# Gathering the edge features in the counting stage and reading them back from DRAM in the attention stage of a four-layer graph kernel

## The chip, the cores and the metric

The kernel runs on one core of a Trainium2 chip. The metric is device time in microseconds (us), the median of several executions. Engines are named as the profile names them: PE is the matrix engine (PEld its weight loads), DVE the vector engine, ACT the scalar engine, POOL the engine that issues indirect DMAs (gathers by a list of indices), SP the queue that issues plain DMAs. A name with q (DVEq, SPq) is that engine's sequencer.

## What is computed

A graph of N = 3125 nodes with 50,000 edges, sorted by destination, goes through four layers, each a graph step and a mixture-of-experts step. Only the first graph step is touched. It is an attention over edges: with h = x·W split into 4 heads of 64,

```python
score(e, head) = leaky(a_src[src[e], head] + b_dst[dst[e], head])      # slope 0.01
weight(e, head) = exp(score - max over the edges of dst)
out[n, head] = sum over edges e with dst[e] = n of weight * h[src[e], head] / sum of weight
x = x + out
```

`dst` is `int(3125 * u**2)` for u uniform, sorted: of the 100 equal chunks of 500 edges, chunk 20·sqrt(j) is the one in which node 128·j is passed. So the first 20 chunks lie in one window of 128 nodes, and later windows are shorter. The counts of edges per pair of nodes (`adj`, and its transpose `adjT`) are needed by the later layers.

## The kernel before

The stages run one after another, with a barrier between them. `attend` runs four: `edge_ranges`, `project_attention` (which writes `feat`, a row of 260 floats for each node: 256 features and 4 scores), `count_edges` and `edge_attention`.

`count_edges` (from L613) goes over 25 strips j of 128 destination nodes (groups g of U = 5), each with 4 windows of 32 nodes. For each tile of 125 edges of a window (a unit) DVE makes two one-hot matrices (`hot_src` L849, `hot_cell` L850, ring of 4) and PE adds their product (L736) to two PSUM banks; ACT copies the banks into a strip (L790, three strips in turn), PE turns it (L717) and ACT copies it into `cnt_sb` (L777, three in turn). For the maximum over the neighbours DVE runs, three strips later, four operations over 3200 columns with two inputs in SBUF (L820, output `junk`). SP stores strip j as soon as it is whole (L695) and then the turned counts of strip j-1 (L688). POOL makes three index tables at the start and is then idle.

`edge_attention` (from L1209) goes over 100 chunks c of 4 tiles. POOL gathers the rows of `feat` by `src`, four indirect DMAs of 125 rows for a chunk, into `got`, a ring of four chunks (L1294); it waits for the message of chunk c-4 (`msg_made`). SP loads the destinations of a chunk, broadcast to 128 partitions (`rows`, L1275, ring of four), and waits for the look-up of chunk c-4 (`looked`). In the turn of chunk c, in this order, DVE compares `rows` of chunk c+2 with the node numbers, once for each window that the chunk touches (`hotT`, L1392), forms the scores of chunk c+1 (`score`, L1395 to L1405: it reduces the look-up and adds the gathered score), multiplies the features of chunk c by the weights (L1422) and compares the edges with the nodes of a window (`hot`, L1429). PE looks up b_dst for chunk c+2 (L1308, closed by a 2-column matmul L1312 whose end is `looked`), and then, for each window of chunk c, adds the messages (L1322, four tiles) and the old sum (L1324, by the identity) in the bank `ag[k]` of that chunk; a 2-column matmul into `scratch` (L1326) marks the chunk as done. ACT takes the exponent (L1351) and copies the bank back to `acc` (L1365, `evicted`). Of the 100 chunks 24 touch two windows. For the second window of such a chunk both `hot` and the first matmul wait until ACT has copied the first window's bank:

```python
e.wait_ge(evicted, p + 1 + 3 * again)   # again = 1 from the second window on
```

The loop is unrolled by four chunks; all engines but POOL run it as a loop on their own sequencer.

Of the kernel before, what the change touches and what calls it, by code (L numbers as in the profile page):

```python
# [87 lines left out]
class Kernel:  # L88
    def __init__(self, nc, inp, out):
# [18 lines left out]
        self.row_a1 = dram("row_a1", [1, NP])  # L108

# [342 lines left out]
ETILES = EDGES // EP  # L452
ROWS = 100
# [159 lines left out]
def count_edges(K):  # L613
# [6 lines left out]
    with Phase(nc, "cnt") as ph:  # L620
# [10 lines left out]
        junk = ph.sb("junk", [P, 2, NP])  # L631
# [13 lines left out]
            ph.sem(n) for n in ("numbered", "seen", "passed", "step", "ready", "zeroed", "row_turned", "asked", "given"))  # L645
        kept = [ph.sem(f"kept{k}") for k in range(U)]
# [23 lines left out]
        with nc.Block() as block:  # L670

            @block.gpsimd
            def _(e):
                approx = dict(allow_small_or_imprecise_dtypes=True)
                e.iota(lanes[:], pattern=[[1, P]], base=0, channel_multiplier=0, **approx).then_inc(numbered, 1)
                e.iota(cells[:].rearrange("p (h t d) -> p h t d", h=2, t=T), pattern=[[DW * DW // 2, 2], [1, T], [DW, DW // 2]], base=0, channel_multiplier=0, **approx).then_inc(numbered, 1)
                e.iota(offset[:], pattern=[[DW * DW, NWIN]], base=0, channel_multiplier=0, **approx).then_inc(numbered, 1)

            @block.sync
            def _(e):  # L680
# [8 lines left out]

                def body(g):  # L690
                    for k in range(U):
                        j = g * U + k
                        e.wait_ge(stripped, 2 * WPT * (j + 1))
                        e.sem_inc(seen, 1)
                        e.dma_start(adj3[:, :, bass.ds(j * P, P)], strip[:, SLOT[k], :, :]).then_inc(laid[k], 16)  # L695
                        if late(j, 1):
                            keep_counts(*ago(g, k, 1))
                turns(e, body)
                keep_counts(G - 1, U - 1)
                for k in range(U):  # L700
                    e.wait_ge(kept[k], 16 * G)
                    e.wait_ge(laid[k], 16 * G)

# [498 lines left out]
CH = 4  # L1202
NCH = ETILES // CH
EC = CH * EP
FW = HEADS * (HD + 1)
WORD = (32, 1024)


def edge_attention(K):  # L1209
# [4 lines left out]
    with Phase(nc, "att") as ph:  # L1214
# [16 lines left out]
        ag = [ph.ps(f"ag{k}") for k in range(4)]  # L1231
        scratch = ph.ps("scratch")
        numbered, tabled, zeroed, x_in, stored, tick, passed = (ph.sem(n) for n in ("numbered", "tabled", "zeroed", "x_in", "stored", "tick", "passed"))
        row_in = [ph.sem(f"row_in{k}") for k in range(4)]
        gathered = [ph.sem(f"gathered{k}") for k in range(4)]
        hotT_made, hotT_used, looked, summed, scored, exp_made, msg_made = (
            ph.sem(n) for n in ("hotT_made", "hotT_used", "looked", "summed", "scored", "exp_made", "msg_made"))
        hot_made, agged, chunk_done, evicted, all_in, step, closing, x_made = (
            ph.sem(n) for n in ("hot_made", "agged", "chunk_done", "evicted", "all_in", "step", "closing", "x_made"))
# [23 lines left out]
        with nc.Block() as block:  # L1263

            @block.sync
            def _(e):
                e.dma_start(x[:], tiles_of(K.xres[0:NP, :])).then_inc(x_in, 16)

                def body(g):
                    for k in range(4):  # L1270
                        c = 4 * g + k
                        if late(c, 4):
                            e.wait_ge(looked, c - 3)
                            e.sem_inc(tick, 1)
                        e.dma_start(rows[:, k, :], bcast(K.dst_row[bass.ds(c, 1), :].rearrange("a n -> (a n)"), P)).then_inc(row_in[k], 16)  # L1275
# [7 lines left out]
            def _(e):  # L1283
# [3 lines left out]
                for c in range(NCH):  # L1287
                    k = c % 4
                    if c >= 4:
                        e.wait_ge(msg_made, c - 3)  # L1290
                        e.sem_inc(tick, 1)
                    for i in range(CH):
                        t = c * CH + i
                        e.indirect_dma_start(got[:, k, i, :], None, K.feat, bass.IndirectOffsetOnAxis(ap=K.src_i[:, t:t + 1], axis=0)).then_inc(gathered[k], 16)  # L1294

            @block.tensor
            def _(e):
                e.sem_inc(hotT_used, 2)

                def look_up(c, k, of_chunk):  # L1300
# [11 lines left out]
                    e.matmul(lk[k % 2][0:EP, 0:2], zero[:, 0:EP], zero[:, 0:2], start=False, stop=True, skip_group_check=True).then_inc(looked, 1)  # L1312

                def gather_sums(c, k, of_chunk):
# [3 lines left out]
                    def pair(w, p, again):  # L1318
                        e.wait_ge(hot_made, p + 1)
                        e.wait_ge(evicted, p + 1 + 3 * again)  # L1320
                        for i in range(CH):
                            e.matmul(ag[k][:, 0:FW], hot[:, k, i, :], msg[:, k, i, :], start=i == 0, stop=False)  # L1322
                        e.wait_ge(evicted, p + 4)
                        e.matmul(ag[k][:, 0:FW], K.ident[:], acc[:, bass.ds(w, 1), :].rearrange("p a f -> p (a f)"), start=False, stop=True).then_inc(agged, 1)  # L1324
                    windows(e, of_chunk, pair)
                    e.matmul(scratch[:, 0:2], zero[:, 0:P], zero[:, 0:2], start=True, stop=True).then_inc(chunk_done, 1)  # L1326
# [17 lines left out]
            def _(e):  # L1344
                e.sem_inc(evicted, 4)

                def exponent(c, k):
                    e.wait_ge(scored, c + 1)
                    if late(c, 4):
                        e.wait_ge(chunk_done, c - 3)  # L1350
# [4 lines left out]
                def body(g):  # L1355
                    word = window_words(e, g)
                    for k in range(4):
# [5 lines left out]
                        def pair(w, p, again):  # L1363
                            e.wait_ge(agged, p + 1)
                            e.copy(acc[:, bass.ds(w, 1), :].rearrange("p a f -> p (a f)"), ag[k][:, 0:FW]).then_inc(evicted, 1)  # L1365
# [7 lines left out]
            def _(e):  # L1373
# [21 lines left out]
                def score(c, k, round_):  # L1395
# [14 lines left out]
                score(0, 0, 0)  # L1410

                def body(g):
                    word = window_words(e, g)
                    for k in range(4):
# [3 lines left out]
                        if not (isinstance(c, int) and c + 1 >= NCH):  # L1418
                            score(c + 1, (k + 1) % 4, g + (k + 1) // 4)
# [834 lines left out]
```

## Time and profile before

| | |
|---|---|
| median of 3 runs | 4498.55 us (4498.23 to 4510.98) |
| the profiled execution | 4496.83 us, of which its span 4495.1 us |
| `count_edges`, about | 142 us to 1073 us of the span |
| `edge_attention`, about | 1073 us to 1778 us of the span |
| busy over the whole span | PE 3132.6 us, DVE 2300.2 us, POOL 1045.8 us, ACT 987.9 us |

The page's busy shares are means over stages with different limits, so they say little here; the two stages that the change touches are read from views of their own stretches. A number in square brackets behind a row is idle time of the engine just before the instruction, and what ended it.

### The profile page before, as it was taken

What the parts mean: (1) busy time and instruction counts of PE and PEld (TensorE: products, weight loads), DVE (VectorE), ACT (ScalarE), POOL (GpSimd) and SP (SyncE); (2) the same over time, 40 slices, a digit from 0 to 9 for tenths busy, and PEclk for the clock granted to TensorE, in tenths of its full rate; (3) what the DMA queues carried; (4) which work ended last, traced back from release to release, by engine and by line L of the source; (5) the groups of instructions that cost most, each with busy time, mean ns of one, the idle gap of its engine ahead of it and who ended that gap; (6) DMA issues with size and microseconds to landing.
All of it is one profiled execution on the core that took longest, in us unless ns stands there. A gap on an engine that the chain in (4) does not pass through costs nothing. (4 is left out here: it accounts for less than half of the span.)

```text
span 4495.1 us, 61433 instructions
## 1 busy us (share of the span) xinstructions
PE 3132.6 (70%) x13212; PEld 2170.7 (48%) x13213; DVE 2300.2 (51%) x4948; ACT 987.9 (22%) x1806; POOL 1045.8 (23%) x825
## 2 busy tenths in 40 slices
PE   3664544443667774799479949999594797796796
PEld 2122222222555553566235546777494464496564
DVE  6567777776444545455643353333435543533543
ACT  0022333332011110122022212222241121242121
POOL 0000000003888873122000002332000254000354
PEclk9566766665788887699899959999896899897898
DMA  2222223333444444511255461221594233397233
GB/s 67 89 73 88 88 88 117 117 117 115 101 101 101 102 97 120 215 30 28 67 196 182 139 265 38 33 33 29 189 318 185 49 58 65 115 330 255 51 58 70
DMA packets 331332, 514.50 MB, mean 114 GB/s; under 512 B 55324, under 2 KB 279648, under 8 KB 322240
## 3 DMA queue, kind: packets, MB, share of 16 engines
q1 hardware_dynamic: 241600, 408.03, 26.3%
q0 software_dynamic: 89600, 104.92, 12.0%
q8 instruction: 58, 0.95, 0.1%
q14 instruction: 74, 0.61, 0.0%
HBM read 357.98 MB, written 160.83 MB: 115 GB/s over the span
## 5 line engine op out<-in xcount | busy, mean ns | idle before, releaser
L2059 PE MATMUL blk_y<-ffn_w,blk_hidT 128*128 x2304 | 537.9, 383 | 28.4 <-DVE blk_hidT L2146 25.0
L1294 POOL DMA_INDIRECT att_got<-feat,edges_src_i x400 | 525.3, 1313 | 135.0 <-issue 112.9
L2005 POOL DMA_INDIRECT blk_xg<-xn,gidx x200 | 195.9, 979 | 1491.5 <-SPq L1991 1413.0
L2038 PE MATMUL blk_h<-ffn_w,blk_xT 128*128 x1152 | 535.4, 600 | 0.8 <-issue 0.8
L736 PE MATMUL cnt_acc<-cnt_hot_cell,cnt_hot_src 125*128 x998 | 314.3, 417 | 308.0 <-DVE cnt_hot_cell L850 254.7
L2059 PEld LDWEIGHTS blk_y<-ffn_w,blk_hidT 128*128 128x128 f32 x2304 | 433.8, 191 | 192.0 <-issue 140.9
L2016 POOL DMA_INDIRECT xres<-blk_y,sidx x200 | 316.9, 1585 | 730.9 <-DVE blk_y L2156 317.3
L1322 PE MATMUL att_ag<-att_msg,att_hot 125*128 125x260 f32 x992 | 330.2, 490 | 168.3 <-DVE att_hot L1429 161.5
L736 PEld LDWEIGHTS cnt_acc<-cnt_hot_cell,cnt_hot_src 125*128 x998 | 103.9, 104 | 520.5 <-issue 486.6
L820 DVE CUSTOM_DVE_ANT_0 cnt_junk<-cnt_a_row,cnt_gone 128x3200 f32<-128x3200 f32 x100 | 343.4, 3488 | 16.6 <-issue 8.2
L2131 DVE TENSOR_TENSOR blk_hid<-blk_h,blk_b 128x512 f32<-128x512 f32 x288 | 195.9, 689 | 282.8 <-PE blk_h L2038 282.4
L1322 PEld LDWEIGHTS att_ag<-att_msg,att_hot 125*128 125x128 f32 x992 | 228.1, 241 | 227.8 <-issue 180.9
L1023 PE MATMUL agg_p<-agg_counts,agg_upper 128*128 128x416 f32 (+1 forms) x800 | 280.0, 350 | 38.0 <-ACT agg_counts L1122 26.9
L2038 PEld LDWEIGHTS blk_h<-ffn_w,blk_xT 128*128 128x128 f32 x1152 | 205.3, 192 | 185.5 <-issue 185.0
L1043 PE MATMUL agg_p<-agg_wgt,agg_feat 128*128 128x384 f32 (+1 forms) x800 | 273.8, 506 | 20.2 <-DVE agg_wgt L1187 15.7
L2153 DVE TENSOR_TENSOR blk_y<-blk_y,ffn_b 128x256 f32<-128x256 f32 x200 | 84.9, 425 | 389.3 <-PE blk_y L2059 333.7
L1023 PE MATMUL agg_p<-agg_counts,agg_lower 128*128 128x416 f32 (+1 forms) x800 | 278.5, 348 | 0.0
L2093 ACT ACTIVATE blk_hid<-blk_hid 128x512 f32<-128x512 f32 x288 | 180.1, 630 | 443.8 <-DVE blk_hid L2131 443.6
L849 DVE TENSOR_SCALAR cnt_hot_src<-cnt_lanes,edges_src_lo 125x128 f16 x499 | 126.9, 254 | 236.8 <-PE cnt_acc L736 132.3
L850 DVE TENSOR_SCALAR cnt_hot_cell<-cnt_cells,cnt_offset,edges_key 125x800 f16 x499 | 241.3, 484 | 0.3 <-issue 0.3
L1043 PEld LDWEIGHTS agg_p<-agg_wgt,agg_feat 128*128 128x128 f32 x800 | 154.0, 193 | 139.3 <-issue 44.0
L1285 POOL IOTA att_mine<- 128x25 f32 x1 | 0.2, 162 | 936.1 <-POOLq L66 936.1
(347 smaller groups left out, 4528.7 us busy)
## 6 DMA issues: line engine op xcount, KB each, us to landing
agg_block<-adj SPq DMA_DIRECT2D x50, 832.0 KB, 4.4
adj<-cnt_strip SPq DMA_DIRECT2D x25, 1600.0 KB, 7.1
adjT<-cnt_counts SPq DMA_DIRECT2D x25, 1600.0 KB, 10.3
agg_block<-adj SPq DMA_DIRECT2D x50, 768.0 KB, 4.1
ffn_w<-in_L_w SPq DMA_DIRECT2D x32, 1024.0 KB, 23.5
agg_block<-adjT SPq DMA_DIRECT2D x25, 832.0 KB, 4.2
agg_feat<-feat SPq DMA_DIRECT2D x150, 128.0 KB, 4.6
agg_block<-adjT SPq DMA_DIRECT2D x25, 768.0 KB, 4.1
```

What stands on the lines that cost most here:

```text
L736: ins = e.matmul(acc[i % 2][h][:, 0:HALF], hot_src[:, at, :].rearrange("p a d -> p (a d)"), hot_cell[:, at, h * HALF:(h + 1) * HALF].rearr ...
L820: e.tensor_tensor_reduce(junk[:, h % 2, :], a_row[:, h, :], gone[:], 1.0, -FAR, ALU.subtract, ALU.max, top_j[:, k, h:h + 1]).then_inc(top_ ...
L850: e.tensor_scalar(hot_cell[:, into, :].rearrange("p a d -> p (a d)"), cells[:], offset[:, bass.ds(w, 1)], K.key[:, bass.ds(t, 1)], ALU.add ...
L1023: ins = e.matmul(ps[4 * i + c][0:M, 0:n], part_[:, s, i * M:(i + 1) * M], counts[:, s, c0:c0 + n], start=isinstance(t, int) and t == 0 and ...
L1043: ins = e.matmul(ps[4 * i + c][0:M, 0:n], feat[:, k, i * M:(i + 1) * M], rhs, start=isinstance(t, int) and t == 0, stop=isinstance(t, int) ...
L1294: e.indirect_dma_start(got[:, k, i, :], None, K.feat, bass.IndirectOffsetOnAxis(ap=K.src_i[:, t:t + 1], axis=0)).then_inc(gathered[k], 16)
L1322: e.matmul(ag[k][:, 0:FW], hot[:, k, i, :], msg[:, k, i, :], start=i == 0, stop=False)
L2005: e.indirect_dma_start(xg[:, b % B4, :], None, K.xn, bass.IndirectOffsetOnAxis(ap=K.gidx[:, b:b + 1], axis=0)).then_inc(gathered[b % B4], 16)
L2016: e.indirect_dma_start(K.xres, bass.IndirectOffsetOnAxis(ap=K.sidx[:, b:b + 1], axis=0), y[:, b % B4, :], None, bounds_check=bound, oob_is ...
L2038: ins = e.matmul(h_ps[f][:, :], xT[:, s, h, :], w1[:, bass.ds(x_, 1), h, f * 512:(f + 1) * 512].rearrange("p a f -> p (a f)"), start=h == ...
L2059: ins = e.matmul(y_ps[s][:, 0:D], hidT[:, s, c, :], w2[:, bass.ds(x_, 1), c, :].rearrange("p a f -> p (a f)"), start=c == 0, stop=c == FC - 1)
L2131: e.tensor_tensor(hid[:, s, f * 512:(f + 1) * 512], h_ps[f][:, :], b1[:, bass.ds(x_, 1), f * 512:(f + 1) * 512].rearrange("p a f -> p (a f ...
```

## The change

The gathers move from `edge_attention` to `count_edges`. There POOL gathers chunk after chunk into a ring of four (`got`), SP stores each chunk to a new DRAM tensor `edge_rows` (one transfer of 125 rows of 4160 bytes), and POOL reuses a place of the ring once its store has landed (`spilled`). SP's stores stand in its queue at fixed places: 12 chunks ahead of strip 0, two ahead of each of strips 1 to 4, four ahead of each later strip. To make room `junk` becomes bf16. In `edge_attention` SP loads each chunk of `edge_rows` with one plain transfer, ahead of the load of `rows`, and both now wait for the message of chunk c-4 where `rows` waited for the look-up of chunk c-4. Beside this the banks of the sums go round by window instead of by chunk, `hot` waits for the matmuls that read it (`hot_used`) instead of the copy by ACT, the first matmul of a window waits for no copy, and the two 2-column matmuls with their semaphores are gone; `score` waits for the last look-up matmul itself.

```diff
# count_edges
-        junk = ph.sb("junk", [P, 2, NP])
+        junk = ph.sb("junk", [P, 2, NP], BF16)
+        got = ph.sb("got", [EP, 4, CH, FW])
# POOL, after the index tables
+                for c in range(NCH):
+                    k = c % 4
+                    if c >= 4:
+                        e.wait_ge(spilled[k], 16 * (c // 4))
+                        e.sem_inc(tick, 1)
+                    for i in range(CH):
+                        t = c * CH + i
+                        e.indirect_dma_start(got[:, k, i, :], None, K.feat, bass.IndirectOffsetOnAxis(ap=K.src_i[:, t:t + 1], axis=0)).then_inc(gathered[k], 16)
# SP
+                def spill(g, n):
+                    e.wait_ge(gathered[n % 4], 16 * CH * (g * (PER_TURN // 4) + n // 4 + 1))
+                    e.sem_inc(seen, 1)
+                    e.dma_start(K.edge_rows[bass.ds(g * PER_TURN + n, 1), :, :].rearrange("a p f -> p (a f)"), got[:, n % 4, :, :].rearrange("p c f -> p (c f)")).then_inc(spilled[n % 4], 16)
...
+                    share = [12, 2, 2, 2, 2] if isinstance(g, int) and g == 0 else [4, 4, 4, 4, 4]
...
+                        for n in range(sum(share[:k]), sum(share[:k + 1])):
+                            spill(g, n)
                         e.wait_ge(stripped, 2 * WPT * (j + 1))
# edge_attention, SP
-                            e.wait_ge(looked, c - 3)
+                            e.wait_ge(msg_made, c - 3)
                             e.sem_inc(tick, 1)
+                        e.dma_start(got[:, k, :, :].rearrange("p c f -> p (c f)"), K.edge_rows[bass.ds(c, 1), :, :].rearrange("a p f -> p (a f)")).then_inc(got_in[k], 16)
                         e.dma_start(rows[:, k, :], ...)
# PE
-                        e.wait_ge(evicted, p + 1 + 3 * again)
+                        slot = bass.ds(p % 4, 1)
+                        into = ag[:, slot, 0:FW].rearrange("p a f -> p (a f)")
                         for i in range(CH):
-                            e.matmul(ag[k][:, 0:FW], hot[:, k, i, :], msg[:, k, i, :], start=i == 0, stop=False)
+                            ins = e.matmul(into, hot[:, k, i, :], msg[:, k, i, :], start=i == 0, stop=False)
+                        ins.then_inc(hot_used, 1)
                         e.wait_ge(evicted, p + 4)
...
-                    e.matmul(lk[k % 2][0:EP, 0:2], ...).then_inc(looked, 1)
-                    e.matmul(scratch[:, 0:2], ...).then_inc(chunk_done, 1)
# DVE
-                    e.wait_ge(looked, c + 1)
+                    e.wait_ge(hotT_used, of_chunk[1] + of_chunk[2] + 2)
...
-                    e.wait_ge(gathered[k], 16 * CH * round_ + 16 * CH)
+                    e.wait_ge(got_in[k], 16 * round_ + 16)
...
-                            e.wait_ge(evicted, p + 1 + 3 * again)
+                            e.wait_ge(hot_used, p + 1 + 3 * again)
```

## Rows read from the trace of the kernel before

**Rows 1.** Costliest groups: line, engine, out<-in, count | busy us, mean ns | idle before.

```profile
L1294 POOL DMA_INDIRECT att_got<-feat,edges_src_i x400 | 525.3, 1313 | 135.0 <-issue 112.9 <-DVE att_msg L1422 22.1
L820 DVE CUSTOM_DVE_ANT_0 cnt_junk<-cnt_a_row,cnt_gone 128x3200 f32<-128x3200 f32 x100 | 343.4, 3488 | 16.6 <-issue 8.2 <-ACT cnt_gone L761 6.2 <-DVE cnt_top_j L820 1.5
L849 DVE TENSOR_SCALAR cnt_hot_src<-cnt_lanes,edges_src_lo 125x128 f16 x499 | 126.9, 254 | 236.8 <-PE cnt_acc L736 132.3 <-issue 104.4
L1326 PE MATMUL att_scratch<-att_zero 128*128 128x2 bf16 x100 | 17.4, 174 | 0.0
```

**Rows 2.** Stretches: length; busy PE, PEld, DVE, ACT, POOL; PE clock, DMA share, GB/s.

```profile
394.00:1022.00 628.00, 292.86 (x1335) 153.82 (x1334) 474.94 (x775) 208.94 (x459) 0.00 (x0) 0.68 0.31 105
1098.00:1446.00 348.00, 238.59 (x1006) 187.01 (x1006) 158.39 (x392) 33.65 (x113) 282.51 (x216) 0.79 0.43 101
```

**Rows 3.** DVE's waits in 1150 to 1250, then 1550 to 1650: total, times, longest.

```profile
DVE att_sa L1402 <- DMA att_got<-feat,edges_src_i: 29.6, 13, 2.8
...
DVE att_hot L1429 <- ACT att_acc L1365: 26.4, 6, 6.5
```

**Rows 4.** Line 1429 alone in a stretch: length, DVE busy, count, clock, DMA.

```profile
1445.90:1747.60 301.70, 41.87 (x61) 0.86 0.40 93
```

**Rows 5.** DVE and PE in order of time: start, us, instruction, idle before.

```profile
1097.54 1.23 DVE L1422 TENSOR_TENSOR att_msg<-att_got,att_msg 125x1024 f32<-125x1024 f32 x1 [0.50 <-ACT att_msg L1351]
...
1445.99 1.22 DVE L1422 TENSOR_TENSOR att_msg<-att_got,att_msg 125x1024 f32<-125x1024 f32 x1
...
1503.81 0.35 DVE L1392 TENSOR_SCALAR att_hotT<-att_rows,att_mine 128x500 f16 x1 [0.60 <-issue]
1504.95 1.22 DVE L1422 TENSOR_TENSOR att_msg<-att_got,att_msg 125x1024 f32<-125x1024 f32 x1
...
1512.04 3.30 PE L1322 MATMUL att_ag<-att_msg,att_hot 125*128 125x260 f32 x8 [1.25 <-DVE att_hot L1429]
1517.01 0.69 DVE L1429 TENSOR_TENSOR att_hot<-att_nodes,edges_dst_col 125x512 f32 x1 [5.53 <-ACT att_acc L1365]
1517.94 2.01 PE L1322 MATMUL att_ag<-att_msg,att_hot 125*128 125x260 f32 x8 [1.76 <-DVE att_hot L1429]
...
1747.65 1.22 DVE L1422 TENSOR_TENSOR att_msg<-att_got,att_msg 125x1024 f32<-125x1024 f32 x1
...
1752.52 2.01 PE L1322 MATMUL att_ag<-att_msg,att_hot 125*128 125x260 f32 x8 [0.37 <-DVE att_hot L1429]
1756.70 2.01 PE L1322 MATMUL att_ag<-att_msg,att_hot 125*128 125x260 f32 x8 [1.73 <-DVE att_hot L1429]
```

**Rows 6.** DMA issues (count, KB each, us to landing), then two short stretches as above.

```profile
att_rows<-dst_row SPq DMA_DIRECT2D x100, 125.0 KB, 3.6
att_x<-xres SPq DMA_DIRECT2D x1, 3200.0 KB, 12.3
...
15.60:17.90 2.30, 0.00 (x0) 0.00 (x0) 0.00 (x0) 0.00 (x0) 0.00 (x0) 1.00 0.56 174
138.20:140.20 2.00, 0.00 (x0) 0.00 (x0) 0.00 (x0) 0.00 (x0) 0.00 (x0) 0.50 0.99 362
```

**Rows 7.** POOL and DVE in order of time: two meetings of a gather with DVE.

```profile
1155.73 1.23 DVE L1422 TENSOR_TENSOR att_msg<-att_got,att_msg 125x1024 f32<-125x1024 f32 x1 [0.58 <-issue]
1155.97 2.07 POOL L1294 DMA_INDIRECT att_got<-feat,edges_src_i  x1 [0.30 <-issue]
...
1518.34 1.21 POOL L1294 DMA_INDIRECT att_got<-feat,edges_src_i  x1 [0.31 <-issue]
1518.87 0.77 DVE L1392 TENSOR_SCALAR att_hotT<-att_rows,att_mine 128x500 f16 x1 [1.16 <-issue]
```

**Rows 8.** DVE in order of time: one unit of the counting stage.

```profile
164.43 0.26 DVE L849 TENSOR_SCALAR cnt_hot_src<-cnt_lanes,edges_src_lo 125x128 f16 x1 [0.28 <-PE cnt_acc L736]
164.60 0.48 DVE L850 TENSOR_SCALAR cnt_hot_cell<-cnt_cells,cnt_offset,edges_key 125x800 f16 x1
```

More of the change, by code:

```diff
@@ L452 @@
 ETILES = EDGES // EP
+CH = 4
+NCH = ETILES // CH
+FW = HEADS * (HD + 1)
 ROWS = 100
@@ L645, in count_edges @@
             ph.sem(n) for n in ("numbered", "seen", "passed", "step", "ready", "zeroed", "row_turned", "asked", "given"))
+        gathered = [ph.sem(f"gathered{k}") for k in range(4)]
+        spilled = [ph.sem(f"spilled{k}") for k in range(4)]
+        tick = ph.sem("tick")
         kept = [ph.sem(f"kept{k}") for k in range(U)]
@@ L702, in _ @@
                     e.wait_ge(laid[k], 16 * G)
+                for k in range(4):
+                    e.wait_ge(spilled[k], 16 * NCH // 4)
             @block.tensor
@@ L1230, in edge_attention @@
         lk = [ph.ps(f"lk{i}") for i in range(2)]
-        ag = [ph.ps(f"ag{k}") for k in range(4)]
-        scratch = ph.ps("scratch")
+        ag = ph.ps("ag", (128, 4, 512))
         numbered, tabled, zeroed, x_in, stored, tick, passed = (ph.sem(n) for n in ("numbered", "tabled", "zeroed", "x_in", "stored", "tick", "passed"))
         row_in = [ph.sem(f"row_in{k}") for k in range(4)]
[L1235 to L1239, printed above, removed]
+        got_in = [ph.sem(f"got_in{k}") for k in range(4)]
+        hotT_made, hotT_used, summed, scored, exp_made, msg_made = (
+            ph.sem(n) for n in ("hotT_made", "hotT_used", "summed", "scored", "exp_made", "msg_made"))
+        hot_made, hot_used, agged, evicted, all_in, step, closing, x_made = (
+            ph.sem(n) for n in ("hot_made", "hot_used", "agged", "evicted", "all_in", "step", "closing", "x_made"))
         PIECES = [(0, 7), (7, 13), (13, 19), (19, 25)]
@@ L1286, in _ @@
                 e.iota(nodes[:], pattern=[[1, NP]], base=-SHIFT, channel_multiplier=0, **approx).then_inc(numbered, 1)
[L1287 to L1294, printed above, removed]
             @block.tensor
@@ L1319, in pair @@
                         e.wait_ge(hot_made, p + 1)
[L1320 removed]
+                        slot = bass.ds(p % 4, 1)
+                        into = ag[:, slot, 0:FW].rearrange("p a f -> p (a f)")
                         for i in range(CH):
[L1322 removed]
+                            ins = e.matmul(into, hot[:, k, i, :], msg[:, k, i, :], start=i == 0, stop=False)
+                        ins.then_inc(hot_used, 1)
                         e.wait_ge(evicted, p + 4)
[L1324 removed]
+                        e.matmul(into, K.ident[:], acc[:, bass.ds(w, 1), :].rearrange("p a f -> p (a f)"), start=False, stop=True).then_inc(agged, 1)
                     windows(e, of_chunk, pair)
[L1326 removed]
                 e.wait_ge(zeroed, 2)
@@ L1364, in pair @@
                             e.wait_ge(agged, p + 1)
[L1365 removed]
+                            e.copy(acc[:, bass.ds(w, 1), :].rearrange("p a f -> p (a f)"), ag[:, bass.ds(p % 4, 1), 0:FW].rearrange("p a f -> p (a f)")).then_inc(evicted, 1)
                         windows(e, of_chunk, pair)
@@ L1393, in compare_rows, with score @@
                     windows(e, of_chunk, pair)
-                def score(c, k, round_):
+                def score(c, k, round_, of_chunk):
                     a = got[:, k, :, D:FW]
                     b = bme[:, k % 2, :].rearrange("p (c v) -> p c v", v=V)
-                    e.wait_ge(looked, c + 1)
+                    e.wait_ge(hotT_used, of_chunk[1] + of_chunk[2] + 2)
+                    e.sem_inc(passed, 1)
                     e.tensor_reduce(bme[:, k % 2, :], lk[k % 2][0:EP, 0:CH * V * 3].rearrange("p (v s) -> p v s", s=3), AX, ALU.add).then_inc(summed, 1)
-                    e.wait_ge(gathered[k], 16 * CH * round_ + 16 * CH)
+                    e.wait_ge(got_in[k], 16 * round_ + 16)
                     e.wait_ge(summed, c + 1)
@@ L1409, in _ @@
                 compare_rows(1, 1, 0, first(1))
-                score(0, 0, 0)
+                score(0, 0, 0, first(0))
                 def body(g):
@@ L1418, in body @@
                         if not (isinstance(c, int) and c + 1 >= NCH):
-                            score(c + 1, (k + 1) % 4, g + (k + 1) // 4)
+                            score(c + 1, (k + 1) % 4, g + (k + 1) // 4, word(k + 1))
                         of_chunk = word(k)
```

10 lines of the change are left out of this document (3 added, 7 removed).

## The prediction

> **What bounds the kernel now.** I read the costliest groups first, then the busy times of single stretches, then DVE's waits inside the attention stage, and last the order of time there. The 400 gathers keep POOL busy for 525.3 us with 135.0 us of gaps between them, 660 us together, which is nearly the whole attention stage [rows 1]. In its first half POOL is busy for 283 of 348 us, DVE only for 158 and PE, at a granted clock of 0.79, for 239 [rows 2]; 81% and gaps of 0.3 us say that POOL issues without a rest. So no chunk can come faster than four gathers, 400 x (1.313 + 0.30) / 100 = 6.45 us. DVE agrees in the first half only: of 100 us there it waits 29.6 us for the gathered rows. In the second half that wait is gone from the head of the list and 26.4 us go to ACT's copy of the bank, the wait of the second window [rows 3]. There the stage already runs at the pace of its compute, and that pace is the floor that the change can reach. Between the messages at 1445.99 and 1747.65 lie 44 chunks [rows 5] with 61 `hot` compares [rows 4], so 27 chunks of one window and 17 of two. From the start times of these 45 messages, the first and last of which stand in the rows, a chunk of one window takes 4.59 us on average and one of two windows 10.46.
>
> In the counting stage POOL does nothing at all, DVE is busy for 475 of 628 us, PE for 293, and the DMA engines for 0.31 [rows 2]. It is the cover for what is moved, and DVE is the engine that sets its pace.
>
> **Attention without the gathers.** The messages run from 1097.54 [rows 5] to 1750.47, the hundredth, 652.9 us and 99 intervals. With the rows there in time these would be 75 chunks of one window at 4.5 us (4.59 less one 2.2 us wait for a gather among the 27) and 24 of two at 10.46: 338 + 251 = 589 us, a gain of 64.
>
> **The second window.** Before, the path from the first window's matmuls to the second's is matmuls, identity matmul, ACT's copy, `hot`, matmuls: 1512.04 to 1517.94, 5.90 us at the low clock, and 1752.52 to 1756.70, 4.18 us at the full one [rows 5]. After, it is matmuls (3.30 or 2.01), `hot` 0.69 and two hand-overs of 0.24 (end of `hot` to start of PE): 4.47 or 3.18. That is 1.43 or 1.00 less; I take 1.25, times 24 = 30 us. The two 2-column matmuls of a chunk (0.17 us for one, the other alike [rows 1]) I cost at nothing: in a chunk of one window PE waits for `hot` at the end anyway (1.25 us in the row at 1512.04). Where PE were last they would give back 0.35 x 99 = 35 us. The added register work (the bank's number on PE and ACT, the sum for `score`'s wait) lies under `hotT`'s 0.35 us on DVE and in PE's wait; uncovered it is about 0.1 us a chunk, 10 us.
>
> **The new wait.** `rows` of chunk c+2 stands behind the load of `got` in SP's queue, and both wait for the message of chunk c-2. DVE asks for `rows` of c+2 before it makes message c. So two chunks take at least one load plus the way from `hotT` to the end of the message, 1503.81 to 1506.17 = 2.36 us [rows 5]. The load: 128 partitions fill the 16 DMA engines (0.99, 362 GB/s, so 22.6 GB/s for one engine), while a transfer of 100 partitions kept 0.56 of 16 busy on average with both ends in it [rows 6]. I read that as ten engines, the largest number up to 16 that divides 100; for 125 partitions that is five. Then 520,000 bytes take 4.6 us. On top comes a fixed part: 3.6 us for the 125 KB of `rows` less 0.35 of transfer is 3.25 us beside the gathers' traffic; 12.3 us for 3200 KB less 9.1 is 3.2 [rows 6]. Without the gathers' traffic I take 2.2, an estimate. Load: 2.2 + 4.6 + 0.4 = 7.2 us (6.4 to 8.3), loop 9.6 for two chunks against 9.0 of compute. Node 128·j is passed at chunk 20·sqrt(j), so the 76 chunks of one window lie in runs (20, then 7, 6, 4 and shorter), which hold 33 such pairs: 33 x 0.6 = 20 us (0 to 55). With all 16 engines the load were 4 us and this term nothing. The Trainium skill (DMA: Bandwidth & Descriptors, "Why a DMA increments its semaphore by 16 and not by 1") states as a general rule that such a transfer runs on the largest number of engines, at most 16, that divides the slowest dimension of both sides; no row shows one of 125 partitions.
>
> Start of the stage: `att_x` (12.3 us [rows 6]) is ahead in the queue, and the first message now needs three loads of 4.95 us behind it: 1074.5 + 12.3 + 14.9 + 1.1 = 1102.8 instead of 1097.5, 5 us more. Attention: 589 - 30 + 20 + 5 = 584 against 653, **a gain of 69 us**.
>
> **The counting stage with the gathers.** Four things can break the cover.
>
> First, DVE holds a gather up. A gather that starts 0.24 us into the two-input L1422 takes 2.07 us instead of 1.21 and ends 1.08 us after that operation [rows 7]. L820 also has two inputs in SBUF and takes 3.49 us four times on end [rows 1], so I let one gather pass per L820. In 394 to 1022 us 80 of them (279 us) pass 80 gathers, and the other 349 us at 1.65 (1.51 and 0.14 for the residue of a running operation) 211: 291 of the 304 that are left after the first 24 chunks. The rest goes into the three last rounds of L820 up to 1067 us. POOL ends near 1075.
>
> Second, a gather holds DVE up. The `hotT` that starts 0.53 us into a gather takes 0.77 us instead of 0.35: it is held until about 0.95 us after the gather's start [rows 7]. A unit has two such operations, 0.17 us apart, in 0.93 us [rows 8]. `hot_src` falls into the 0.42 us with a chance of 0.45 and loses 0.21, `hot_cell` alone with 0.18 and loses 0.34: 0.155 us a gather, 48 us for the 400 - 88 outside L820. Half of it I hide in the slack of the units that wait for PE (236.8 us idle ahead of L849 [rows 1] less 499 x 0.28 [rows 8] = 97 us): +25 us. Bounds 0 and 312 x 0.42 = 131.
>
> Third, SP's queue and the DMA engines. POOL's wait for `spilled` holds up only gathers. SP, blocked by a late chunk, holds back strip j and the counts of j-1, for which ACT waits three strips later; at 30 us a strip a delay of some 45 us is covered, beyond that it counts in full. On the five engines a store takes 4.6 us, 80 x 4.6 = 368 us of 628 (0.59), beside 0.31 and the gathers (at most the 0.43 of the attention stage times 500/628, 0.34) [rows 2]. That is up to 1.24 on these engines, 150 us too much; but the 0.43 counts every gather packet at the time it took beside others, so it is an upper end, and without the gathers the sum is 0.90.
>
> Fourth, L820 with a bf16 output: both inputs stay f32, so 0.
>
> The ends of these paths lie together, so the latest is later than each: near 1100 us, and the last store, strip and counts land behind it. I take **+40 us** (0 to 131).
>
> **Sum.** -69 + 40 = -29 us: 4496.8 - 29 = 4468 for the profiled execution, whose span is 4495.1; the median of the runs is 1.7 us above it, so 4469.
>
> **Rivals.**
> - Slower: gathers hold DVE up more than one `hotT` shows. The point is 69 / 312 = 0.22 us of exposed delay for each gather; at the 0.42 of the row, all exposed, it is +131 - 69: 4559. Against it: half the units have slack. If DVE were held for the whole 1.21 us, it would lose about 0.6 us a gather, 187 us, and the time were 4615. The Trainium skill (SBUF — State Buffer, "Who interferes with whom") has the pair of ports locked for the whole instruction. The 0.77 us row speaks against that length.
> - No change: the stores on five engines and one gather per L820 set the stage, which then ends 80 us later: 4508.
> - Plain transfers spread over 16 engines: no loop term (-20), stores cheap, stage +25: 4496.8 - 89 + 25 = 4433.
> - PE sets the pace of attention. At the low clock a chunk of one window needs 3.30 us for its four tiles [rows 5], a quarter of that for the identity and some 1 us of look-ups, 5.2 us, and one of two about 10: 390 + 240 + 5 = 635, a gain of 18; with +40: 4519. For it: 0.79 in the first half; against it: the clock rose to 0.86 where chunks came faster [rows 4].
>
> **How the numbers follow.** Forecast 0.50, DVE held up 0.15 (0.02 of it at the whole instruction), stores and L820 0.12, 16 engines 0.15, PE 0.08. The range goes from the best sums (attention -95 with +5) to +45 (attention -60 with +105): 4405 to 4545; it leaves 2 in 10. 0.3%, 13.5 us, is about what a measurement can tell from no change. The forecast's own spread puts 0.42 below, 0.05 inside and 0.03 above that; with the 16-engine case 0.57 faster, 0.15 the same, 0.28 slower.
>
> **What would show it.** Right: POOL idle in attention; its DVE waits for rows or `got` about 1 us a chunk in the first 20 chunks and none later; two-window chunks near 9.2 us; in counting, gathers of about 3 us beside L820, L849 and L850 longer by some tenths where they meet a gather, the stage ending near 1110. Wrong: L850 at twice its 484 ns, a SP queue that holds the strips back, or messages still 6 us apart.

## The result, and the profile after

The changed kernel takes 4565.43 us (median of four runs, 4553.45 to 4570.58) against 4498.75 before (four runs too): a ratio of 1.0138, 95% interval 1.0112 to 1.0164. It is slower by 67 us, where the forecast was 4469 and the range ended at 4545.

Where the time went is read by stages. The times are those of the first and last instructions and messages in the two traces, in us:

| | before | after |
|---|---|---|
| span | 4495.1 | 4562.8 |
| last maximum of the counting stage ends | 1066.8 | 1089.6 |
| counting stage ends | 1073.4 | 1139.7 |
| first message of the attention stage | 1097.5 | 1170.5 |
| the 99 intervals between messages | 652.9 | 643.8 |
| from the attention stage's end to the end of the span | 2715.4 | 2720.2 |

So the counting stage lost 66.3 us, the start of the attention stage 6.7, and the intervals gave back 9.1; for these two together a gain of 69 had been forecast. The remainder (5 us later on, nothing in the tail of the attention stage) is of no account.

The costliest groups of after that answer to [rows 1], as line, engine, operation, count | busy us, mean ns | idle before and its releaser:

```profile
L694 POOL DMA_INDIRECT cnt_got<-feat,edges_src_i x400 | 676.8, 1692 | 296.6 <-DMA edge_rows<-cnt_got 184.0
...
L850 DVE CUSTOM_DVE_ANT_0 cnt_junk<-cnt_a_row,cnt_gone 128x3200 bf16<-128x3200 f32 x100 | 344.3, 3488 | 34.2 <-issue 23.0
...
L879 DVE TENSOR_SCALAR cnt_hot_src<-cnt_lanes,edges_src_lo 125x128 f16 x499 | 156.3, 313 | 217.0 <-issue 115.0
L880 DVE TENSOR_SCALAR cnt_hot_cell<-cnt_cells,cnt_offset,edges_key 125x800 f16 x499 | 266.5, 534 | 0.1
```

The gathers are longer than in the attention stage (1692 ns instead of 1313), and POOL also waits 184.0 us for the stores that free its slots. The two compares of a unit are longer by 59 and 50 ns. The maxima with the bf16 output take what they took, 3488 ns, but VectorE stands idle ahead of them for 34.2 us instead of 16.6 [rows 1].

That idle time is most of the delay of the last maximum, which is 22.8 us. Up to there VectorE is busy for 26.0 us more (699.7 instead of 673.7, overlapping instructions counted once), its idle time ahead of the compares has fallen by 19.8 (217.0 instead of 236.8 [rows 1]), and that ahead of the maxima has grown by 17.6; it also began 0.9 us earlier. SP's waits, then ACT's, in 135 to 1140, as line, releaser: total us, times, longest:

```profile
SPq L712 <- DMA cnt_got<-feat,edges_src_i: 468.7, 64, 22.8
...
ACT cnt_counts L807 <- DMA adjT<-cnt_counts: 9.5, 3, 6.0
```

L712 stands ahead of a store: SP waits there for gathers, and strips and counts wait behind it. ACT's copy of the counts, which waited for no store before, now waits for a store of counts to land. Of the 34.2 us ahead of the maxima, though, the profile puts 23.0 to "issue", so what held each maximum is not shown; the experiments show only with which part of the change this time comes and goes.

The last strips in SP's queue, before:

```profile
998.70 0.37 SPq L695 DMA_DIRECT2D adj<-cnt_strip  x1
...
1023.57 0.37 SPq L695 DMA_DIRECT2D adj<-cnt_strip  x1
1024.05 16.57 SPq L688 DMA_DIRECT2D adjT<-cnt_counts  x2
```

and after:

```profile
1083.92 0.39 SPq L723 DMA_DIRECT2D adj<-cnt_strip  x1
1084.42 9.06 SPq L705 DMA_DIRECT2D adjT<-cnt_counts  x1
1097.55 21.17 SPq L713 DMA_DIRECT2D edge_rows<-cnt_got  x4
1118.83 0.39 SPq L723 DMA_DIRECT2D adj<-cnt_strip  x1
1119.33 10.38 SPq L705 DMA_DIRECT2D adjT<-cnt_counts  x2
```

The last two strips leave 85 and 95 us later than before. Between them stand four stores (L713) that SP could not issue until their gathers had landed; the last gather ends on POOL at 1110.4. The last maximum had ended at 1089.6: from there to 1139.7 the stage waits for POOL and SP alone.

In the attention stage VectorE's waits in 1210 to 1330, as engine, tile, line, releaser: total us, times, longest:

```profile
DVE att_hotT L1409 <- DMA att_rows<-dst_row: 37.4, 16, 3.6
DVE att_bme L1417 <- issue: 11.3, 18, 1.2
```

Before, the head of that list was the wait for the gathered rows ([rows 3], 29.6 us of 100). Now it is the wait for `rows`, the small transfer, and it is as long. In order of time, as start, duration, instruction, idle before it:

```profile
1242.46 1.23 DVE L1440 TENSOR_TENSOR att_msg<-att_got,att_msg 125x1024 f32<-125x1024 f32 x1 [0.60 <-ACT att_msg L1368]
...
1243.91 0.28 SPq L1300 DMA_DIRECT2D att_got<-edge_rows  x1
1244.38 0.33 SPq L1301 DMA_DIRECT2D att_rows<-dst_row  x1
...
1248.08 0.28 SPq L1300 DMA_DIRECT2D att_got<-edge_rows  x1
...
1248.62 0.33 SPq L1301 DMA_DIRECT2D att_rows<-dst_row  x1
...
1251.49 0.35 DVE L1409 TENSOR_SCALAR att_hotT<-att_rows,att_mine 128x500 f16 x1 [3.09 <-DMA att_rows<-dst_row]
...
1253.01 1.22 DVE L1440 TENSOR_TENSOR att_msg<-att_got,att_msg 125x1024 f32<-125x1024 f32 x1
...
1257.81 0.35 DVE L1409 TENSOR_SCALAR att_hotT<-att_rows,att_mine 128x500 f16 x1 [2.98 <-DMA att_rows<-dst_row]
...
1259.33 1.22 DVE L1440 TENSOR_TENSOR att_msg<-att_got,att_msg 125x1024 f32<-125x1024 f32 x1
```

The message at 1242.46 frees a slot; `rows` is issued at 1244.38 behind `got` and used 7.11 us later; the message two chunks on follows at 1253.01, 10.55 us after the first. The next pair takes longer: `rows` issued at 1248.62 is used at 1257.81, 9.19 us later. The trace's packets, in order of time, show why. A `got` load is 125 packets of 4160 bytes, some five at a time, 198 ns each on average in the median load (most take 161), 5.1 us in all (the first of these two from 1244.82 to 1249.97). The load issued at 1248.08 gets its first packet at 1249.99, and its last one ends at 1256.18. Of the 128 packets of the `rows` issued at 1244.38, 88 run by 1247.96. The other 40, five sixteenths, come only when `got` is nearly through, from 1249.61 on, together with 88 of the next `rows`; the transfer has landed at 1250.70.

### The profile page after: what moved, and what is told of

It reads as the page before. It is cut to its first block and busy times, and to the rows that moved or that the text cites. A ratio compares the mean times of both kernels' runs of the same rounds, so it can differ in the third digit from the quotient of the medians.

```text
span 4562.8 us, 61851 instructions
## 1 busy us (share of the span) xinstructions
PE 3122.5 (68%) x13012; PEld 2161.6 (47%) x13013; DVE 2325.1 (51%) x4948; ACT 986.1 (22%) x1806; POOL 1199.2 (26%) x825
## 5 line engine op out<-in xcount | busy, mean ns | idle before, releaser
L694 POOL DMA_INDIRECT cnt_got<-feat,edges_src_i x400 | 676.8, 1692 | 296.6 <-DMA edge_rows<-cnt_got 184.0
L850 DVE CUSTOM_DVE_ANT_0 cnt_junk<-cnt_a_row,cnt_gone 128x3200 bf16<-128x3200 f32 x100 | 344.3, 3488 | 34.2 <-issue 23.0
L1053 PE MATMUL agg_p<-agg_counts,agg_upper 128*128 128x416 f32 (+1 forms) x800 | 280.3, 350 | 37.8 <-ACT agg_counts L1152 26.8
L879 DVE TENSOR_SCALAR cnt_hot_src<-cnt_lanes,edges_src_lo 125x128 f16 x499 | 156.3, 313 | 217.0 <-issue 115.0
L880 DVE TENSOR_SCALAR cnt_hot_cell<-cnt_cells,cnt_offset,edges_key 125x800 f16 x499 | 266.5, 534 | 0.1
L1152 ACT CAST agg_counts<-agg_block 128x1664 fp32r<-128x1664 f32 (+1 forms) x100 | 151.4, 1536 | 218.0 <-PE agg_p L1053 116.2
```

Source lines behind the costliest of these rows:

```text
L850: e.tensor_tensor_reduce(junk[:, h % 2, :], a_row[:, h, :], gone[:], 1.0, -FAR, ALU.subtract, ALU.max, top_j[:, k, h:h + 1]).then_inc(top_ ...
L880: e.tensor_scalar(hot_cell[:, into, :].rearrange("p a d -> p (a d)"), cells[:], offset[:, bass.ds(w, 1)], K.key[:, bass.ds(t, 1)], ALU.add ...
L1053: ins = e.matmul(ps[4 * i + c][0:M, 0:n], part_[:, s, i * M:(i + 1) * M], counts[:, s, c0:c0 + n], start=isinstance(t, int) and t == 0 and ...
```

## The experiments

Eight kernels; each of the first seven undoes or isolates one part. The kernel before, run beside them on the same chips, took 4503.5 us (one run, beside e1 to e4) and 4500.6 us (median of nine, beside e5 to e8). Each of e1 to e7 ran once, e8 five times.

**The order of two issues.** e1_rows_first issues `rows` ahead of `got`:

```diff
+e.dma_start(rows[:, k, :], bcast(...)).then_inc(row_in[k], 16)
 e.dma_start(got[:, k, :, :]..., K.edge_rows[...]...).then_inc(got_in[k], 16)
-e.dma_start(rows[:, k, :], bcast(...)).then_inc(row_in[k], 16)
```

> The changed kernel with one line moved: in the attention stage SP issues a chunk's rows of destinations (rows) ahead of its load of edge features (got), instead of behind it. In the changed kernel the last packet of rows ends 5.6 to 8.2 us after its issue, about when the got load issued just before it ends, and VectorE waits for rows (37.4 us in 1210 to 1330). Theory A (rows standing behind got on the DMA engines that got uses set the pace; 99 intervals between messages take 643.8 us): rows land in 2 to 4 us, the loop of two chunks (10.5 us) no longer binds, two one-window chunks cost about 9 us where the two loads of 5.1 us and the two-window chunks let them, and the 99 intervals take 560 to 600 us; the first 20 intervals, without a two-window chunk, stay near 5.5 us because a got load alone takes 5.1 us. Rival B (the five DMA engines' throughput is the bound everywhere, the order is indifferent): 635 to 650 us. Rival C (the PE and DVE chain of a chunk is the bound): 635 to 650 us and VectorE's waits move from rows to the look-up. Counting stage as in the changed kernel (last maximum near 1090, end near 1140).

Measured: 4488.5 us, the 99 intervals 571.8 us. VectorE's waits in 120 us of the first run of one-window chunks (1202 to 1322):

```profile
DVE att_bme L1417 <- issue: 14.5, 24, 1.2
DVE att_hotT L1409 <- DMA att_rows<-dst_row: 8.7, 9, 1.1
```

37.4 us have become 8.7. The intervals fell by 72 us with the same bytes on the same five engines, so rivals B and C fall: it was the place of `rows` behind `got`. Two numbers of theory A were wrong. `rows` lands after 4.5 us in the median, not 2 to 4, and the first 20 intervals are 4.66 us each, not 5.5. The packets show more speed than the 5.1 us a load on which that was built: a packet of `got` takes 169 ns on average in the median load here instead of 198, and loads that follow one another end some 4.4 us apart.

**Sixteen engines.** e2_sixteen makes the tile and its DRAM copy 128 rows high:

```diff
-self.edge_rows = dram("edge_rows", [NCH, EP, CH * HEADS * (HD + 1)])
+self.edge_rows = dram("edge_rows", [NCH, 128, CH * HEADS * (HD + 1)])
-got = ph.sb("got", [EP, 4, CH, FW])
+got = ph.sb("got", [P, 4, CH, FW])
```

> The changed kernel with the tile got of both stages and the DRAM tensor edge_rows made 128 partitions high instead of 125 (the last three hold nothing that is used), so that the store and the load of a chunk have 128 rows of 4160 bytes. Theory A (a transfer of 125 rows is worked by five DMA engines with 25 packets each of 200 ns; 128 rows are spread over sixteen with 8 each): a load's packets take 1.6 to 2.2 us instead of 5.1, rows land 2.5 to 3.5 us after issue instead of 5.9, and the 99 intervals take 530 to 560 us instead of 643.8, with one-window chunks at 4.1 to 4.5 and two-window chunks at 9.2. In the counting stage a slot of got comes back some 3 us earlier per chunk, so the stage ends 5 to 30 us before 1139.7. Rival B (the packets of a load are limited by DRAM or the SBUF side, not by the number of engines): packets of a load still end 5 us after they start, 640 us. Whole kernel by A 4430 to 4460, by B 4560.

Measured: 4443.8 us, 99 intervals 565.5 us (one-window chunks 4.62, two-window 9.31 on average), counting stage ends at 1104.0. The issues, as count, KB each, median us to landing:

```profile
att_got<-edge_rows SPq DMA_DIRECT2D x100, 520.0 KB, 3.5
...
att_rows<-dst_row SPq DMA_DIRECT2D x100, 125.0 KB, 3.4
```

In the changed kernel the same `rows` took 6.4 us in the median. A load's packets now take 2.2 us from first to last in the median, where they took 5.1: three rows more, and less than half the time. The Trainium skill (DMA: Bandwidth & Descriptors, "Why a DMA increments its semaphore by 16 and not by 1") has the number of engines as the largest one up to 16 that divides the slowest dimension of both sides; for 125 that is five and for 128 sixteen. Both traces agree, with 5.1 us against 2.2, and with the 40 of 128 packets of `rows` that stood behind `got` above. Three numbers of theory A missed: the one-window chunk at 4.62 instead of 4.1 to 4.5, the intervals at 565.5 instead of 530 to 560, and the counting stage, which ended 35.7 us earlier instead of 5 to 30.

In the counting stage this kernel tells more than was expected of it. Its compares are as long as in the changed kernel (156.1 and 269.6 us), yet its last maximum ends at 1070.6, not 1089.6, and VectorE's idle time ahead of the maxima is 17.4 us, about as before. The 22.8 us there were not the gathers' hold on VectorE.

**The order of stores and strips.** e3_share has 13, 7, 6, 6 and 4 stores ahead of strips 0 to 4, then 4, 3, 3, 3 and 3:

```diff
-share = [12, 2, 2, 2, 2] if isinstance(g, int) and g == 0 else [4, 4, 4, 4, 4]
+share = [13, 7, 6, 6, 4] if isinstance(g, int) and g == 0 else [4, 3, 3, 3, 3]
```

> The changed kernel with another order of stores in SP's queue of the counting stage: ahead of the strips 0 to 4 stand 13, 7, 6, 6 and 4 stores of edge features instead of 12, 2, 2, 2 and 2, and ahead of the later strips 4, 3, 3, 3 and 3 of each five instead of 4 each. In the changed kernel POOL stands idle for some 120 us between 245 and 415 because the stores that free its slots wait in SP's queue behind strips 1 to 4, its last gather ends at 1110.4, and the last strip leaves at 1118.8 although its maxima ended at 1089.6. Theory A (the tail of the counting stage comes from that order): gathers are some 9 chunks ahead by 434, the last gather ends between 990 and 1060, the stage ends 6 to 15 us behind the last maximum, near 1100 instead of 1139.7, and the whole kernel takes 4515 to 4535. Rival B (gathers held by the maxima of L850 are the bound: 3.1 us each where one meets a maximum, 2.3 us on average from 414 on): the gathers done early come back at the end only in part, stage end 1120 to 1140. Attention stage as in the changed kernel (644 us).

Measured: 4517.8 us; last gather ends 1035.7, stage 1094.3, last maximum 1087.7, intervals 641.0. Theory A holds for the tail: 43.5 us behind the last maximum (50.1 less the 6.6 of before) have become nothing. The last maximum is still 21 us late. More than half of that is there by the 251st of the 499 units (503 us instead of 490), after strips 1 to 3 have left 10 to 34 us later than before, behind stores (strip 2 at 340.2 instead of 313). Idle time ahead of the maxima is 27.6 us here.

**The banks alone.** e4_banks keeps the gathers in the attention stage and the rest of the change there (banks by window, no two-column matmuls); nothing is moved to the counting stage.

```diff
 def pair(w, p, again):
-    e.wait_ge(evicted, p + 1 + 3 * again)
+    e.wait_ge(hot_used, p + 1 + 3 * again)
```

> The attention stage of the changed kernel, but with its edge features gathered by POOL within the attention stage as in the kernel before; no gathers and no stores of edge features in the counting stage. What is left of the change: PSUM banks by window instead of by chunk, the wait on hot_used, no two-column matmuls, rows waiting for messages instead of look-ups, bf16 junk. Theory A (a chunk with two windows gets 1.1 us cheaper, 10.34 to 9.24 us on average, and most of that is kept where compute sets the pace): 99 intervals 620 to 635 us against 652.9 before, the first 20 unchanged at 6.45 us each because gathers bound them, counting stage as before (last maximum near 1067, end near 1073), kernel 4465 to 4485. Rival B (gathers at 6.05 us a chunk catch the gain up): 645 to 655 us, kernel within 10 us of before.

Measured: 4493.3 us, 10.3 below the kernel before, and 648.2 us for the intervals: rival B. The second window's compare follows the first's after 4.21 us on average instead of 5.40, and a two-window chunk takes 9.36 instead of 10.34, but the one-window chunks went from 5.46 to 5.70: the gathers of a chunk, which follow those of the one before after 6.41 us in the median in both kernels, take the gain back.

**Gathers alone, stores alone.** Both have e4's attention stage, and what they bring or store is used by nothing. e5_gathers puts the 400 gathers into the counting stage without stores; e6_stores the 100 stores without gathers.

```diff
-e.wait_ge(spilled[k], 16 * (c // 4))
+e.wait_ge(gathered[k], 16 * CH * (c // 4))
```

> The attention stage of e4_banks (it gathers its own edge features), and in the counting stage the 400 gathers of the changed kernel without its 100 stores: a slot of got is gathered into again as soon as its gathers have landed, and what they bring is used by nothing. Question: what do the gathers alone cost the counting stage? In the changed kernel L879 and L880 are busy 156.3 and 266.5 us against 126.9 and 241.3 in the kernel before, and the last maximum ends 22.8 us later; in e2_sixteen they are busy 156.1 and 269.6 us and the last maximum ends only 3.8 us later. Theory A (the gathers lengthen those two by some 55 us in all, nearly all of it beside waits that VectorE has anyway; the 22.8 us came from strips and counts standing behind stores): busy 150 to 160 and 260 to 272 us, last maximum 1067 to 1074, stage end 1073 to 1081, 99 intervals between messages as in e4_banks (648), kernel 0 to 10 us above e4_banks's 4493. Rival B (the gathers' hold on VectorE is the 22.8 us): last maximum 1080 to 1095, kernel 15 to 30 above.

```diff
-e.wait_ge(gathered[n % 4], 16 * CH * (g * (PER_TURN // 4) + n // 4 + 1))
+e.wait_ge(filled, 1)
```

> The attention stage of e4_banks, and in the counting stage the 100 stores of the changed kernel (125 rows of 4160 bytes each, in the same places of SP's queue) of a tile that POOL fills once, without gathers; what is stored is used by nothing. Question: what do the stores alone cost? Theory A (a store costs only where it waits for gathers; by itself it takes 5 us of five DMA engines beside strips of 1600 KB): L849 and L850 as in the kernel before (127 and 241 us), strips leave within 8 us of their times before, last maximum 1066 to 1070, stage end 1073 to 1085. Rival B (the traffic on five DMA engines by itself holds strips and counts back): last maximum 1075 to 1090, end above 1090.

Measured: e5 4489.6 us, last maximum 1069.2, stage end 1075.8; e6 4490.3 us, 1066.9 and 1073.5. The compares in e5:

```profile
L869 DVE TENSOR_SCALAR cnt_hot_cell<-cnt_cells,cnt_offset,edges_key 125x800 f16 x499 | 270.3, 542 | 0.3 <-issue 0.3
L868 DVE TENSOR_SCALAR cnt_hot_src<-cnt_lanes,edges_src_lo 125x128 f16 x499 | 156.4, 313 | 211.9 <-issue 111.4
```

and in e6:

```profile
L874 DVE TENSOR_SCALAR cnt_hot_src<-cnt_lanes,edges_src_lo 125x128 f16 x499 | 126.8, 254 | 237.4 <-PE cnt_acc L761 130.0
L875 DVE TENSOR_SCALAR cnt_hot_cell<-cnt_cells,cnt_offset,edges_key 125x800 f16 x499 | 241.3, 484 | 0.3 <-issue 0.3
```

The gathers lengthen the compares by 58.6 us in sum, the stores by nothing. That sum counts twice what overlaps: the two compares of a unit run into each other, and the time in which at least one of them runs rises by 28.9 us (355.0 instead of 326.1). The idle time ahead of the first compare falls by 25.5 (237.4 to 211.9), so that the last maximum moves by only 2.4 us. Theory A in both, but for e5's total, 4 us below e4's instead of 0 to 10 above. Each half alone is nearly free; the cost comes where stores wait for gathers and gathers for stores.

**Stores from another queue.** e7_pool_queue lets POOL issue the stores two chunks behind its gathers, so that SP's queue is that of the kernel before. 125 rows and the attention stage stay as changed.

```diff
+def spill(c):
+    e.wait_ge(gathered[c % 4], 16 * CH * (c // 4 + 1))
+    e.dma_start(K.edge_rows[...], got[:, c % 4, :, :]...).then_inc(spilled[c % 4], 16)
...
 e.indirect_dma_start(got[:, k, i, :], None, K.feat, ...).then_inc(gathered[k], 16)
+    if c >= 2:
+        spill(c - 2)
```

> The changed kernel with its stores of edge features issued by POOL, two chunks behind its gathers, instead of by SP between the strips and counts; 125 rows and five DMA engines as in the changed kernel, attention stage unchanged. SP's queue in the counting stage is that of the kernel before. Theory A (the cost of the counting stage, 22.8 us at the last maximum and 43.5 us of tail behind it, comes from the one order of stores, strips and counts in SP's queue: gathers stand idle some 174 us for slots whose store waits behind a strip, and later strips leave up to 95 us late behind stores that wait for gathers): strips leave within 10 us of their times before, last maximum 1067 to 1075, the last gather ends before 1050, stage end 1074 to 1085, kernel 4495 to 4510. Rival B (stores through POOL cost POOL and VectorE as much as they save: each issue by software, more writes held against VectorE): last maximum 1085 to 1110. Rival C (gathers and five-engine stores are slow by themselves): last gather after 1080, stage end above 1100.

Measured: 4498.2 us. Last gather 999.3, last maximum 1074.9, stage end 1081.5, intervals 635.4.

```profile
POOL cnt_got L699 <- DMA edge_rows<-cnt_got: 9.1, 8, 3.7
...
1032.53 0.37 SPq L723 DMA_DIRECT2D adj<-cnt_strip  x1
```

POOL's wait for its slots is 9.1 us instead of 184.0, and the last strip leaves at 1032.5 instead of 1118.8. Every number of theory A is met, and 58 of the counting stage's 66 us are gone. But the queue is not all that changed, although the expectation speaks of five engines here too. Of the last store, issued by POOL at 1003.25, up to 15 packets are under way at once, of SP's stores in e6 never more than 8: POOL's stores are not held to the five engines. So e7 shows what order and engines cost together. How they share it is read from four kernels, by the end of the counting stage against 1073.4 before (the early stores of e3 and e8 differ a little in their order):

| | five engines | sixteen engines |
|---|---|---|
| stores as in the changed kernel | +66.3 | +30.6 (e2) |
| more stores early | +20.9 (e3) | -0.4 (e8, below) |

Either remedy takes more than half, neither takes all. Rival B falls here; rival C falls with e5 and e6, not with e7.

**Both remedies.** e8_both is e2_sixteen with stores ahead of the strips in a number that gathers can keep up with.

```diff
+share = [13, 6, 5, 6, 6] if isinstance(g, int) and g == 0 else [4, 3, 3, 3, 3]
```

> e2_sixteen (128 rows, sixteen DMA engines for the store and the load) with more stores early in SP's queue of the counting stage: 13, 6, 5, 6 and 6 ahead of strips 0 to 4, then 4, 3, 3, 3 and 3 ahead of each five. Theory A (what is left of the counting stage's cost in e2_sixteen, 1104.0 against 1073.4, is POOL's 152 us of waiting for slots before 434): last gather 990 to 1060, last maximum 1067 to 1076, stage end 1074 to 1090, 99 intervals between messages 560 to 570, kernel 4412 to 4430, faster than the kernel before by 1.5 to 2 per cent. Rival B (stores put ahead of strips 1 to 4 hold these strips back as in e3_share, where strip 2 left at 340 instead of 316): last maximum 1080 to 1090, kernel 4425 to 4445.

Measured: 4413.91 us (4407.29 to 4414.23, five runs), 0.9801 of the kernel before, 95% interval 0.9787 to 0.9814. Last gather 1011.2, last maximum 1066.4, stage end 1073.0, intervals 566.1. SP's last strips and the first and last messages:

```profile
998.45 0.38 SPq L725 DMA_DIRECT2D adj<-cnt_strip  x1
...
1024.01 0.38 SPq L725 DMA_DIRECT2D adj<-cnt_strip  x1
...
1095.61 1.22 DVE L1442 TENSOR_TENSOR att_msg<-att_got,att_msg 125x1024 f32<-125x1024 f32 x1 [0.49 <-ACT att_msg L1370]
...
1661.73 1.22 DVE L1442 TENSOR_TENSOR att_msg<-att_got,att_msg 125x1024 f32<-125x1024 f32 x1 [0.99 <-ACT att_msg L1370]
```

The strips leave when they left before, although POOL gathers 400 times beside them, and the whole gain of the attention stage is kept. This version beats both kernels, by 2.0% and, against the 4565.43 us above, by 3.3%.

## Why the prediction was wrong, step by step

The forecast was 96 us too low. 65 of them lie in the 99 intervals (579 forecast, 643.8 measured) and 26 in the counting stage.

**What bounds the kernel: right.** The floor of the attention stage without gathers, 589 less 30 = 559 us, is nearly what e2 and e8 reach (565.5 and 566.1). The sum has 75 chunks of one window and 24 of two where the 99 intervals hold 76 and 23, the last chunk having no message behind it; by its own prices the floor would have been some 5 us lower. Start of the stage: +5 forecast, +6.7 measured.

**The second window: right.** Its compare follows 5.40 us after the first's before, 4.11 after: 1.28 us, times 24 = 31, against 30. e4 adds what the sum did not need: while gathers bound the stage, this is worth 5 us.

**The new wait: the step that failed in the attention stage.** Forecast 20 us (0 to 55), measured 643.8 - 566.1 = 78. The load was right (7.2 us; `rows` was used 7.11 us after its issue, though the packets of `got` took 5.1 of it and not 4.6) and so were the five engines. Three things were wrong.
- The loop of two chunks is 10.55 us, not 9.6: 0.69 us from the message's end to the issue of `rows`, and 0.4 between `hotT` and the look-up's sum, were missing.
- Each load was costed as if it found the engines free. The second load of a pair starts 4 us behind a load of 5.1 on the same five engines, so its `rows` takes 9.2 us and not 7.1, and the loops of the first 20 chunks run from 10.5 to 14.5 us.
- It was said that the wait appears in the first 20 chunks and "none later", although the sum itself counts pairs of chunks in the later runs. In 1550 to 1650, deep in the second half, it stands second in VectorE's list:

```profile
DVE att_hot L1447 <- PE att_ag L1341: 16.7, 5, 4.3
DVE att_hotT L1409 <- DMA att_rows<-dst_row: 13.0, 5, 3.3
```

From the 55th chunk on, the chunks of one window took 4.53 us on average before, 5.37 after and 4.71 in e8.

**The counting stage.** +40 forecast (0 to 131), +66.3 measured, for another reason.
- A gather held by a maximum: right. 80 were forecast to meet one; 85 of 400 took over 2 us, 3.1 us for most. In e5, where no store holds POOL back, its last gather ends at 903.5; in the changed kernel it was the wait for slots that made it late.
- A gather that holds VectorE: too dear. 48 us were forecast for 312 gathers; the durations of the two compares rise by 54.6 us in sum, but the time in which one of them runs by only 25.3 (28.9 in e5). Half was costed as exposed, 25 us; e5 shows 2.4. That the last maximum came out 22.8 us late looks like a hit of that term and is none: e2, with the same hold, has it 3.8 us late.
- SP's queue: here the step failed, in the sentence that POOL's wait for `spilled` "holds up only gathers". Two stores each ahead of strips 1 to 4 kept POOL idle for some 120 us early. So much the forecast had counted: 24 chunks by 394 us, and the trace has 96 gathers by then. It put at nothing some 70 us that POOL waited for slots after that, and ended its path at 1075, where the last gather ended at 1110.4. SP stood 468.7 us waiting for gathers, with strips behind it. The delay grew past the 45 us that were said to be covered: 85 us at strip 23. With it came both the 22.8 us at the last maximum and the 43.5 us of tail (by which way it reaches the maxima is not shown). Another order takes the tail away (e3) but not the first, sixteen engines the first (3.8 left in e2) but not the tail (26.8 left); both together take both (e8). "A SP queue that holds the strips back" stands among the prediction's own signs of being wrong.
- bf16 maxima: 0, right.

**The rivals.** The one that named this place (stores and one gather per L820, 4508) priced the counting stage at 80, near the 66, but kept the full gain of the attention stage. The range ended at 4545 because it let the attention stage gain 60 us at the worst, although the new wait's own bound was 55; the gain was 2 (9.1 less the 6.7 of the start). In both stages much of the cost came from transfers on five engines that stand ahead of others in SP's queue. "DVE held up" (4559) has nearly the time that was measured and the wrong cause. The Trainium skill (SBUF — State Buffer, "Who interferes with whom") has the pair of ports locked for the whole instruction; here 400 gathers of 1.2 us and more cost VectorE 28.9 us of compares (e5), 0.07 us for each, so the measurement speaks for a short hold.

## What to carry to other kernels

A transfer that replaces a gather takes a place in a queue: cost not only its own time but what stands behind it, at the rate of the DMA engines that its first dimension lets it use, with the transfer before it still running. Where work moves under cover into a stage whose order is written out by hand, check that what it waits for is ahead of need at every step from the first, because a delay that "holds up only" the moved work comes back through the shared queue at the end. Three unused rows and another share of stores turned a loss of 1.4% into a gain of 2.0%.

## What was not expected of the hardware

- A packet of 4160 bytes took 198 ns on average in the median of the changed kernel's `got` loads and 169 ns in e1, where `rows` goes ahead and the loads follow more closely; on sixteen engines (e2) some 210. The median packet took 161 ns in all three, so it is the long ones that differ (9%, 3% and 17% of the packets took over 200 ns). Why is not shown.
- A load of 125 rows took 5.1 us from its first packet to its last, and one of 128 rows, as long each, 2.2 us (e2).
- A store of 125 rows had up to 15 packets under way at once when POOL issued it (e7), and at most 8 when SP did (e6).
- Gathers lengthened the two compares of a unit by 58.6 us in sum, and VectorE's busy time by half of that, without the stage becoming measurably longer (2.4 us at the last maximum, e5).
